# Node tiles of the sum layers in steps between product pieces, and count blocks of the attention pass between message groups in four banks

**Trace summary.** The page is one execution under the profiler, slowest core; times in us unless marked ns, Lnnn a source line. Parts: engine busy times, 40 slices in busy tenths (PEclk is TensorE's granted clock), DMA queues, the critical chain, the costliest instruction groups (busy, mean ns, idle before and its releaser), DMA issues. The chain is left out here.

```text
span 6490.8 us, 76286 instructions
## 1 busy us (share of the span) xinstructions
PE 3850.2 (59%) x21855; PEld 2951.2 (45%) x21856; DVE 2344.7 (36%) x6655; ACT 525.9 (8%) x909; POOL 4000.1 (62%) x4168
## 2 busy tenths in 40 slices
PE   5666666666888867777744554453444443444444
PEld 4443434344777766665533333333333333333333
DVE  6766666665333344444421111121111112122222
ACT  2212122212000000000000000000000000000000
POOL 4555455553655544344357777767777776777776
PEclk8767667767877777777755555555555555555555
DMA  4222222222544444444422222222222221222221
GB/s 111 80 69 83 68 77 73 75 72 80 133 124 127 122 141 117 120 127 131 118 63 66 79 78 78 79 87 54 56 56 56 56 56 48 55 56 56 56 56 53
DMA packets 443479, 534.26 MB, mean 82 GB/s; under 512 B 132494, under 2 KB 357263, under 8 KB 443335
## 3 DMA queue, kind: packets, MB, share of 16 engines
q0 software_dynamic: 133920, 276.53, 16.1%
q1 hardware_dynamic: 230983, 133.99, 7.9%
q10 hardware_dynamic: 78432, 122.26, 5.3%
HBM read 409.35 MB, written 124.17 MB: 82 GB/s over the span
## 5 line engine op out<-in xcount | busy, mean ns | idle before, releaser
L669 POOL DMA_INDIRECT msgs<-table_rel,idx x1664 | 1583.8, 952 | 590.8 <-issue 590.5
L921 PE MATMUL bank<-wo,msgs 128*128 128x40 f32 x4992 | 1139.6, 413 | 1150.8 <-DMA msgs<-table_rel,idx 810.5
L921 PEld LDWEIGHTS bank<-wo,msgs 128*128 128x128 f32 x4992 | 1085.2, 327 | 1230.0 <-DMA msgs<-table_rel,idx 730.8
L669 POOL DMA_INDIRECT msgs<-table_gin,idx x832 | 796.7, 958 | 891.0 <-DMA idx<-src_i 565.9
L669 POOL DMA_INDIRECT msgs<-table,idx x832 | 821.2, 987 | 718.9 <-DMA idx<-src_i 421.9
L669 POOL DMA_INDIRECT msgs<-table_basis,idx x832 | 793.8, 954 | 271.5 <-issue 270.0
L919 PE MATMUL bank<-wo,msgs 128*128 128x80 f32 x1664 | 403.8, 429 | 552.5 <-DMA msgs<-table_basis,idx 383.5
L1362 DVE TENSOR_TENSOR acc<-acc,bank 128x40 f32 x624 | 122.8, 197 | 1490.9 <-PE bank L921 1449.1
L919 PEld LDWEIGHTS bank<-wo,msgs 128*128 128x128 f32 x1664 | 367.8, 329 | 589.2 <-DMA msgs<-table_basis,idx 353.1
L961 PE MATMUL bank<-msgs,xs 128*128 128x160 bf16 x5148 | 476.5, 263 | 48.9 <-DMA msgs<-links 24.0
L961 PEld LDWEIGHTS bank<-msgs,xs 128*128 128x128 bf16 x5148 | 450.7, 113 | 61.2 <-issue 35.0
(11 more groups left out here) (230 smaller groups left out, 3977.0 us busy)
## 6 DMA issues: line engine op xcount, KB each, us to landing
msgs<-links SPq DMA_DIRECT2D x156, 320.0 KB
link_third<-links SPq DMA_DIRECT2D x104, 320.0 KB
msgs<-table_rel,idx POOLq DMA_INDIRECT x1664, 2.5
links<-wo ACTq DMA_DIRECT2D x104, 250.0 KB, 2.1
table_rel<-stage ACTq DMA_DIRECT2D x50, 512.0 KB, 3.0
links<-wo ACTq DMA_DIRECT2D x104, 240.0 KB
table_rel<-late ACTq DMA_DIRECT2D x48, 512.0 KB, 3.1
msgs<-links SPq DMA_DIRECT2D x52, 360.0 KB
```

Source lines behind the costliest of these rows:

```text
L669: pool.indirect_dma_start(out=msgs[k][:, c, 0:width], out_offset=None, in_=tables[p], in_offset=bass.IndirectOffsetOnAxis(ap=idx[k][:, c:c ...
L921: m = pe.matmul(o[:, 0:W], msgs[k][:, c, 0:D], wo[k][:, 0, c, :], **st)
```

**Old kernel.**

- time, median of 3: 6485.49 us
- profiled execution: its time / its span: 6492.54 us / 6490.8 us
- TensorE (PE) busy: 3850.2 us, 59%
- VectorE (DVE) busy: 2344.7 us, 36%
- ScalarE (ACT) busy: 525.9 us, 8%
- GpSimd (POOL) busy: 4000.1 us, 62%
- granted TensorE clock, mean: 0.642
- attention pass / first sum layer / second sum layer: about 1605 / 730 / 930 us

**Computes.**

```python
def gat(x):    # attention, one head
    xt = x @ W; r = rel_emb[edge_type_64] @ W_r
    att = leaky_relu(xt[src] @ a1 + r @ a2 + xt[dst] @ a3, 0.2)
    e = exp(att - att.max())
    return segment_sum(e / (segment_sum(e, dst)[dst] + 1e-10) * xt[src], dst)
def gin(h, Wa, ba, Wb, bb):
    return relu((h + segment_sum(h[src], dst)) @ Wa + ba) @ Wb + bb
def rgcn(x, W, root, bias):                      # 8 relations
    msgs = einsum("ni,rio->rno", x, W)[edge_type_8, src]
    mean = segment_sum(msgs, (edge_type_8, dst)) / max(count(edge_type_8, dst), 1)
    return mean.sum(relations) + x @ root + bias
x = layernorm(x + gat(x))
x = layernorm(x + gin(relu(gin(x, W1a, b1a, W1b, b1b)), W2a, b2a, W2b, b2b))
x = layernorm(x + rgcn(relu(rgcn(x, W[0], root[0], bias[0])), W[1], root[1], bias[1]))
x = layernorm(x + basis(x))                      # 2 bases, weights coeff[edge_type_8]
```

**Change tried.** In the sum layers `edge_pass` is replaced by `gin_pass`: a tile's `node` steps are put into one turn and its `end` steps into the next, each step between two pieces of the turn's own work, on TensorE and VectorE alike. ScalarE's part of the tile, of its own order, is unchanged but for the bank it reads. The type counts are added at two partition offsets from the start (`SETS` 40 in place of 72), so the product that spread them and two of three splitting steps go. The biases are added as three bfloat16 parts in one product of depth 3, where a float32 product of depth 1 was. In the second sum layer the own rows are added by VectorE, where an identity product was. The relation tables use banks 2 and 3, where banks 0 and 1 were.

In the attention pass a position mask covers all 1960 columns, where it covered one half; four banks (2, 3, 6, 5) take a quarter of the columns each, two mask buffers stand where three half-wide ones were, and the masks and their products are cut into pairs of blocks placed between the steps of the attention group. The target one-hots move from PSUM to SBUF (`gat_hot`).

The first hunks are tables and the common order of the turns; of the two `gin_turn`, `gin_steps` pairs the first is TensorE's, the second VectorE's; the last hunks are VectorE's attention turn. `normed` is the norm that stood in `node`; `take_wide` copies a table half out of bank 3. Eight leading blanks are taken off each line.

```diff
-    GIN1: (["zin", "hi", "rest", "mid", "low", "midrows", "lowrows", "zero", "xrest", "xlow"],
-   ["hidden", "rows", "xhi", "xmid"], ["own", "counts", "lin", "rows"]),
-    GIN2: (["zin", "stats", "aggr", "rstd", "out", "zero"], ["hidden", "std", "store", "keep"],
+    GIN1: (["zin", "hi", "mid", "hirows", "zero", "xrest", "xlow"],
+   ["hidden", "rows", "xhi", "xmid"], ["own", "lin", "rows"]),
+    GIN2: (["zin", "sum", "stats", "aggr", "rstd", "out", "zero"], ["hidden", "std", "store", "keep"],
    ["own", "lin", "rows", "back"]),
...
+    FOURTHS = [round(i * COLS / 4) for i in range(5)]
...
+gat_hot = [oh[:, j * 8:(j + 1) * 8, :] for j in range(2)]
...
+BUILD = (2, 3, 6, 5)
...
+def gin_pass(eng, p, needed, off, turn, sweep, steps=None, setup=None, restore=None, main=None, begin=None, end=None,
+             apart=False):
+    def run(T, kind=None, tile_=None, first=False):
+        t = eng.snap(off + T)
+        def at(name, stage):
+            if steps and name == kind:
+                steps(kind, stage, tile_[0], t, T, *tile_[1:])
+        turn(T, t, first, at)
...
+    with eng.Fori(int(apart), LAG + 1) as T:
+        run(T)
+    with eng.Fori(0, FULL - 1) as j:
+        first = eng.snap(j * C + (LAG + 1))
+        for u in range(C):
+            run(eng.snap(first + u), {0: "node", 1: "end"}.get(u), (j,))
+    after = (FULL - 1) * C + LAG + 1
+    run(after, "node", (FULL - 1,))
+    if after + 1 < NB - 1:
+        with eng.Fori(after + 1, NB - 1) as T:
+            run(T)
...
+            for u in (2 * k, 2 * k + 1):
+                act.wait_ge(pos_used, act.snap(T * (SQ * QUAD) + QUAD * (u + 1)))
+                for h in range(2):
+                    act.wait_ge(links_out[h], act.snap(T * (16 * SQ) + 16 * u))
+                    first, end = FOURTHS[2 * h], FOURTHS[2 * h + 2]
...
-        def make_links(k, T):
-            for n in range(k * SQ, (k + 1) * SQ):
...
+        def make_links(u, chunks, T):
+            for c in chunks:
+                i = u * QUAD + c
+                if c == 0:
                     pe.wait_ge(low_ready, pe.snap(T * SQ + (u + 1)))
-                pe.wait_ge(cleared, pe.snap(T * 16 + max(clear)))
-                for c in range(QUAD):
...
-                    pe.wait_ge(pos_ready, pe.snap(T * (8 * QUAD) + (n * QUAD + c + 1)))
-                    pe.matmul(bank[left][:, 0:m], low_hot[u % 2][:, c, :], hot[:, 0:m], **st)
-                    pe.matmul(bank[right][:, 0:width - m], low_hot[u % 2][:, c, :], hot[:, m:width], **st).then_inc(pos_used, 1)
+                    pe.wait_ge(cleared, pe.snap(T * 16 + 4 * u))
+                pe.wait_ge(pos_ready, pe.snap(T * (SQ * QUAD) + (i + 1)))
+                for n in range(4):
+                    m = pe.matmul(bank[BUILD[n]][:, 0:FOURTHS[n + 1] - FOURTHS[n]], low_hot[u % 2][:, c, :],
+                                  pos_ring[i % 2][:, FOURTHS[n]:FOURTHS[n + 1]], start=c == 0, stop=c == QUAD - 1)
+                m.then_inc(pos_used, 1)
...
+                middle(1)
             for k in range(2):
+                building = p == GAT and links
+                if building:
+                    make_links(2 * k, (0, 1), T)
...
+                    if building and q == 0:
+                        make_links(2 * k, (2, 3), T)
+                    if building and q == 2:
+                        make_links(2 * k + 1, (0, 1), T)
+                if building:
+                    make_links(2 * k + 1, (2, 3), T)
...
-                if middle and k == 0:
-                    middle(1)
-                if p == GAT and links:
-                    make_links(k, T)
...
+        def gin_turn(T, r, _, at):
             u = pe.snap(off + T)
             landed_before = T * (16 * QUAD)
+            at("node", 0)
             if p == GIN1:
                 linked(T, (0, 1, 2))
+                at("node", 1)
                 gathered(T, 0, r, landed_before)
-                linked(T, (3, 4, 5))
+                linked(T, (3,))
+                at("node", 2)
+                linked(T, (4, 5))
+                count(u)
                 gathered(T, 1, r, landed_before)
-                count(u)
             if p == GIN2:
+                at("end", 0)
                 linked(T, (0,))
+                at("end", 1)
                 pick(T, 0, u)
-                linked(T, (1, 2))
+                linked(T, (1,))
+                at("end", 2)
+                linked(T, (2,))
+                at("node", 1)
                 gathered(T, 0, r, landed_before)
                 pick(T, 1, u)
+                at("end", 3)
                 linked(T, (3,))
+                at("node", 2)
                 pick(T, 2, u)
+                at("end", 4)
                 linked(T, (4, 5))
                 gathered(T, 1, r, landed_before)
                 pick(T, 3, u)
...
+        def gin_steps(kind, stage, i, t, done, *place):
...
+            if kind == "node" and stage == 0:
+                pe.wait_ge(v, va)
+                pe.wait_ge(a, aa)
+                for k in range(m):
+                    for j in range(3):
+                        last_mm = pe.matmul(bank[2][:, k * P:(k + 1) * P],
+                                            xs[:, bass.ds(rows0 + k, 1), j, :].rearrange("p t c -> p (t c)"), ident_b[:],
+                                            start=j == 0, stop=j == 2)
+                last_mm.then_inc(tt, 1)
+            if kind == "node" and stage == 1:
+                after(v, va, 0, "zin")
+                pe.matmul(bank[2][:, 0:n], mat("W1a" if p == GIN1 else "W2a"), part(0, n), start=True, stop=True).then_inc(tt, 1)
+            if kind == "node" and stage == 2:
+                after(a, aa, 1, "hidden")
+                for k in range(m):
+                    pe.matmul(rows[:, k, :], ones_b[:], brow("b1b" if p == GIN1 else "b2b"), start=True, stop=False)
+                    last_mm = pe.matmul(rows[:, k, :], part(1, n)[:, k * P:(k + 1) * P], mat("W1b" if p == GIN1 else "W2b"),
+                                        start=False, stop=True)
+                last_mm.then_inc(tt, 1)
+            if p == GIN2 and kind == "end":
+                if stage == 0:
+                    after(v, va, 0, "out")
+                    for k in range(m):
+                        last_mm = pe.transpose(by_tile(2)[:, k, :], rows_of(p, place)[:, k, :], ident[:])
+                    last_mm.then_inc(tt, 1)
+                else:
+                    wide_tables(i, stage - 1, *place)
+        def wide_tables(i, k, *place):
+            first, n, rows0, m = tile(i, *place)
+            if k == 0:
+                pe.wait_ge(a, pe.snap(i * KA + KA))
+            if k < m:
+                own = part(3, n)[:, k * P:(k + 1) * P]
+                pe.wait_ge(s["lo_taken"], rows0 + k)
+                pe.matmul(bank[2][:], own, tw[:, 0:512], start=True, stop=True).then_inc(s["lo_ready"], 1)
+                pe.wait_ge(s["hi_taken"], rows0 + k)
+                pe.matmul(bank[3][:], own, tw[:, 512:1024], start=True, stop=True).then_inc(s["hi_ready"], 1)
...
-            if p in GINS:
...
-            if p == GIN1:
-                pe.matmul(bank[6][0:SETS, 0:n], spread[0:NREL, :], acc[0:NREL, 1, cols], start=True, stop=True).then_inc(tt, 1)
...
-                for k in range(m):
...
-                    pe.matmul(rows[:, k, :], ones[0:1, :], brow("b1b" if p == GIN1 else "b2b"), start=True, stop=False)
-                    if p == GIN2:
-                        pe.matmul(rows[:, k, :], ident[:], part(4, n)[:, part_k], start=False, stop=False)
...
-            for n in range(k * SQ, (k + 1) * SQ):
...
-                for c in range(QUAD):
-                    i, at = n * QUAD + c, (u % 2) * QUAD + c
-                    dve.wait_ge(pos_used, dve.snap(T * (8 * QUAD) + max(0, i - 2)))
-                    vec.tensor_scalar(pos_ring[i % 3][:, 0:end - first], count_row[:, first:end], pos[:, at:at + 1], None,
-                                      ALU.is_equal).then_inc(pos_ready, 1)
+        def make_low(u, T):
+            dve.wait_ge(pos_used, dve.snap(T * (SQ * QUAD) + max(0, (u - 1) * QUAD)))
+            for c in range(QUAD):
+                at = (u % 2) * QUAD + c
+                ins = vec.tensor_scalar(low_hot[u % 2][:, c, :], count_row[:, 0:D], low_f[:, at:at + 1], None, ALU.is_equal)
+            ins.then_inc(low_ready, 1)
+        def make_pos(u, chunks, T):
+            for c in chunks:
+                i, at = u * QUAD + c, (u % 2) * QUAD + c
+                dve.wait_ge(pos_used, dve.snap(T * (SQ * QUAD) + max(0, i - 1)))
+                vec.tensor_scalar(pos_ring[i % 2], count_row, pos[:, at:at + 1], None, ALU.is_equal).then_inc(pos_ready, 1)
...
+                if p == GIN1:
+                    if q == 0:
+                        dve.wait_ge(counted, u + 1)
+                    for h in range(2):
+                        add_count(h * GQ + q, fc[h][q], u)
...
+        def gin_turn(T, r, _, at):
             u = dve.snap(off + T)
+            at("node", 0)
```

(129 more changed lines are left out.)

293 lines of the change are left out of this document (124 added, 169 removed).

**Outcome.** The kernel now needs 6.5% less time.

The kernel after takes 6069.07 us (median, 6054.52 to 6074.31), the kernel before 6485.77 us beside it: a ratio of 0.9352, 95% interval 0.9341 to 0.9363, or 417 us less. The profiled execution took 6063.83 us, its span is 6062.0 us.

The account below looks back on a forecast made before the run. The prediction took TensorE to bound the sum layers and VectorE the attention pass. From 6485 us it took 110 for the first sum layer, 160 for the second and 70 for the attention pass: 6145 us, range 6040 to 6270.

Parts of the forecast that it names:

- In the sum layers TensorE sets the pace: Both sum layers: TensorE bounds the time, busy 598.22 of 730 us and 709.87 of 930 us.
- Waits of the tile: Sum layers: tile steps placed between product pieces fill TensorE's waits, gaining 65 us in the first and 115 in the second.
- The products that stay keep their length: Sum layers: only dropped work and waits were counted as gains; the remaining products got no term.
- Dropped work: Sum layers: type spread, identity product and float32 bias products go, about 4 us a tile, 45 us in each layer.
- The gathers do not bind: Sum layers: 416 gathers of 958 ns are a floor of 399 us a layer, with gaps on top.
- The attention pass, 70 us: Attention pass: of 200 us of VectorE waits over 1605 us, a third is kept as gain, 70 us.
- VectorE sets the pace: Attention pass: VectorE bounds the time, making position masks is its largest piece; it waits 113.4 us in 900 for free masks.
- whole-width masks cost the same in all and fill the waits of the maximum: Attention pass: full-width masks take no more time in all and occupy the waits of the maximum; no separate size.
- The way to the other side: Attention pass: woven masks lengthen each group's chain by 7 us, 52 groups cost 360 us, time about 6575; slower had chance 0.04.
- the three later stages: Stages after the second sum layer: they keep their work and stay as they are.

**Why the prediction was right in its sum and wrong in some of its terms.**

The prediction was 6145 us in a range of 6040 to 6270, and 6069 us came out. The main cause is the one it named: in the two sum layers the node tile, until then a block in which TensorE waited for VectorE and ScalarE, was cut into steps between products of the turn. With the tile as a block again and all else kept, the kernel took 6321 us, so 252 of the 417 us are this. The rest of the gain, 165 us, is cheaper arithmetic and a shorter type count in the same layers. The attention pass gave nothing: with its old order put back the kernel took 6068 us.

By the traces of before and after, the two sum layers took 425 us less. TensorE waited 195 us less, products that were dropped or made cheaper had taken 118 us, and the products that both kernels have were busy 112 us less.

- **In the sum layers TensorE sets the pace: right.** It was busy 591 of 725 and 733 of 965 us; after, 496 of 563 and 598 of 702.
- **Waits of the tile, 65 us in the first sum layer and 115 in the second: right in size, in the second layer partly by luck.** TensorE's idle time fell by 67 and by 129 us. The prediction held that what TensorE does not use is mostly the node tile. In the first layer 72 of its 134 us of idle time stood ahead of the tile's products, and 60 of them went. In the second only 65 of 232 us stood there; 84 stood ahead of the products that pick type counts, a part of them right behind a tile (2.89 us in one case), and 63 were waits for the load of count matrices. Those fell too, to 44 and 18 us. Without the 45 us at the load, for which the forecast has no term, 84 would have stood against its 115.
- **The products that stay keep their length: wrong, and this is the step that failed in the sum layers.** The forecast counted waits and dropped products and put the rest at nothing. The rest gave 112 us, at a granted clock of 0.87 and 0.93 in place of 0.76 and 0.78. Weaving is what brought it: between the kernel with the tile as a block and the kernel after, with the same products, busy time fell by 118 us (and waits by 145), at a clock of 0.87 and 0.93 in place of 0.81 and 0.82. In the block kernel, after a tile with waits of 1.95 and 3.70 us, 24 count products took 3.38 us at a granted clock of 0.54 to 0.61 where they take 1.83 at 1.00, which is 2.4 GHz. That the clock is a cause and no mere companion was tried: with its gaps filled by 1208 products that nobody reads, the block kernel was granted 0.87 and 0.91 and took 6241 us, 80 less. The added products were busy 95 us, and all others together 109 us less than without them. The Trainium skill, in "TensorE: Matmul & The Clock Gate", Part 1, section "What's actually happening", says that "the default state is throttled, and activity releases the throttle". By that sentence added work could pay, and this run agrees, with its 80 us.
- **Dropped work, 90 us: too small.** In the trace of before, the products that were dropped or made cheaper stand for 118 us. All that the block kernel keeps of the change is worth 165 us. With float32 biases and the identity product put back in that block kernel it took 6382 us, so these two are about 61. The 104 left were not split by a run; the rows that bear on it are the spread product's 24.4 us of busy time and the 55.1 us that TensorE waited, ahead of a tile's first product, for VectorE to add the type counts.
- **The gathers do not bind: no longer so in the first layer.** The forecast took 958 ns a gather and named the gaps between them without a price. In the trace after, gathers in the first sum layer start 1.25 us apart, one behind the other; 416 of them are 520 us of the 563. The layer has come down nearly to that floor. TensorE still waited for their data at times, 22.3 us in all.
- **The attention pass, 70 us: wrong; it gave nothing.** The steps that failed are "VectorE sets the pace" and "whole-width masks cost the same in all and fill the waits of the maximum". The masks even cost 74 us less to write (751 ns a whole one, 982 for two halves), and no time was gained, while with half of each count product left out on TensorE, and VectorE's masks as they are, 103 us were: TensorE's products stand in the chain of this pass. The waits of the maximum were filled, TensorE's went from 230 to 29 us. But its waits for masks went from 51 to 176 us, and the products that build the count matrices, moved among these waits, were busy 642 us where they had been busy 447. TensorE's work in the pass came to 1080 us where it had been 1012, at a clock of 0.65 in place of 0.71. VectorE's waits for a free mask went from 198 to 282 us, and 114 us of waits for the group's sums came on top. The forecast had noted this wait itself without giving it a price; in TensorE's queue all eight mask blocks of a group, each four products long, now stand ahead of its sums, six of them behind its maximum. With the last two blocks moved behind the sums the kernel took 6049 us, about 20 less, though the ranges of the two overlap. How the rest divides between the queue, the clock, and two buffers of whole masks in place of three of half ones was not tried.
- **The way to the other side, longer groups in the attention pass:** it came to 9 us in the trace and not 360.

The errors had opposite signs: the sum layers gave 425 us by the trace and not 270, the attention pass -9 and not 70, and the three later stages, put at nothing, 13. That the sum came out within 76 us owes something to this.

**What to carry to other kernels.**

When a block of waits is broken up, count two gains: the waits themselves, and the products behind them that ran at half clock; the granted clock of the stretch tells whether the second is there. A cheap trial is to fill the gaps with products that nobody reads. Work of an engine moved ahead of a result that another engine needs must be counted into that engine's wait, or the time saved there comes back as idle time at the next instruction. And a product moved among waits may run at the lower clock: in the attention pass the products that build the count matrices were busy 195 us more.

**What the runs showed of the hardware that was not expected.**

Adding work to TensorE made the kernel faster: 1208 products of 127 columns, put into waits, took 80 us off. The reverse was seen too: with the attention pass's count products nearly halved, the granted clock there fell from 0.65 to 0.54, and its message products, 128x40 in float32, went from 354 to 414 ns on average.

```profile
L963 PE MATMUL bank<-wo,msgs 128*128 128x40 f32 x1664 | 304.4, 354 | 118.7 <-DVE wo L1748 118.7
...
L964 PE MATMUL bank<-wo,msgs 128*128 128x40 f32 x1664 | 386.5, 414 | 117.0 <-DVE wo L1749 117.0
```

VectorE's comparison of a row with a number per partition, 16-bit in and out, took 751 ns for 1960 columns and 491 ns on average for 1000 or 960: two halves cost 231 ns more than the whole.
